# Attention with 16 heads of 64: queries and keys from three float32r products with 256 moving columns, two batches at a time

**Profiler page.** The page is one execution under the profiler, slowest core; times in us unless marked ns, Lnnn a source line. Parts: engine busy times, 40 slices in busy tenths (PEclk is TensorE's granted clock), DMA queues, the critical chain, the costliest instruction groups (busy, mean ns, idle before and its releaser), DMA issues. The chain is left out here.

```text
span 1879.6 us, 47573 instructions
## 1 busy us (share of the span) xinstructions
PE 1597.1 (85%) x14893; PEld 1275.7 (68%) x14893; DVE 1273.3 (68%) x3700; ACT 1044.8 (56%) x3515; POOL 878.7 (47%) x1004
## 2 busy tenths in 40 slices
PE   3884669999999994587499998899949899888999
PEld 1673448888888883577366666688936555556888
DVE  4787876666666664126488888766728899878555
ACT  2452127667767672354387786444437777763443
POOL 2675433333333332554466664333389888822220
PEclk8555559999999997799599999999968999999999
DMA  8441139990000001232000000000000000000000
GB/s 298 108 114 42 50 67 129 128 109 0 0 0 0 0 1 54 59 88 59 14 10 9 10 8 6 1 1 1 1 18 17 17 14 15 11 5 2 14 14 19
DMA packets 144735, 71.11 MB, mean 38 GB/s; under 512 B 62576, under 2 KB 135168, under 8 KB 144224
## 3 DMA queue, kind: packets, MB, share of 16 engines
q1 hardware_dynamic: 142112, 64.38, 17.3%
q0 software_dynamic: 2496, 5.13, 0.8%
HBM read 43.30 MB, written 26.18 MB: 37 GB/s over the span
## 5 line engine op out<-in xcount | busy, mean ns | idle before, releaser
L1331 ACT ACTIVATE a_prob<-psum,a_neg_max 128x128 f32<-128x128 f32 x1024 | 281.9, 423 | 36.3 <-DVE a_neg_max L1110 36.0
L955 ACT ACTIVATE a_prob<-psum,a_neg_max 128x128 f32<-128x128 f32 x512 | 180.8, 379 | 126.6 <-DVE a_neg_max L876 126.6
L1110 DVE TENSOR_REDUCE a_neg_max<-psum 128x4 f32<-128x512 f32 x256 | 164.1, 683 | 76.8 <-PE psum L1235 76.8
L1245 PE MATMUL psum<-ident,a_prob 128*128 128x128 f32 x1024 | 164.8, 285 | 35.0 <-DVE a_probT L1117 25.4
L932 POOL TENSOR_TENSOR a_prob<-a_prob,a_rden 128x512 f32<-128x512 f32 x128 | 130.3, 1036 | 124.7 <-DVE a_rden L914 124.7
L1079 POOL TENSOR_TENSOR a_qk_rstd<-a_qk_var,minus_half 128x32 f32<-128x32 f32 x32 | 173.9, 5435 | 29.6 <-DVE a_normed L1148 28.5
L1245 PEld LDWEIGHTS psum<-ident,a_prob 128*128 128x128 f32 x1024 | 114.7, 144 | 72.9 <-ACT a_prob L1331 34.9
L212 POOL TENSOR_TENSOR a_ln_rstd<-a_ln_var,minus_half 128x1 f32<-128x1 f32 x96 | 52.9, 551 | 219.7 <-DVE a_ln_var L207 219.7
L876 DVE TENSOR_REDUCE a_neg_max<-psum 128x4 f32<-128x512 f32 x128 | 82.5, 686 | 102.5 <-PE psum L791 98.9
L2075 DVE TENSOR_TENSOR mlp_wact<-mlp_act,mlp_choice 128x512 f32<-128x512 f32 x128 | 88.5, 692 | 92.4 <-PE psum L1877 91.9
L1915 ACT ACTIVATE mlp_sil<-psum 128x512 f32<-128x512 f32 x128 | 76.6, 598 | 117.7 <-DVE mlp_act L2068 88.0
(11 more groups left out here) (386 smaller groups left out, 4306.4 us busy)
## 6 DMA issues: line engine op xcount, KB each, us to landing
expert_rows<-a_zeros SPq DMA_DIRECT2D x16, 1088.0 KB, 15.2
m_mb<-running_max_rows SPq DMA_DIRECT2D x32, 256.0 KB, 3.4
f_w<-in_experts SPq DMA_DIRECT2D x64, 64.0 KB, 1.8
a_cv<-in_ctxT SPq DMA_DIRECT2D x64, 64.0 KB, 1.8
mlp_x_slot<-expert_rows SPq DMA_DIRECT2D x46, 64.5 KB, 1.9
mlp_w<-in_f_w1b SPq DMA_DIRECT2D x8, 258.0 KB, 4.3
X<-in_x SPq DMA_DIRECT2D x4, 512.0 KB, 6.3
ctxT<-in_ctxT SPq DMA_DIRECT2D x1, 2048.0 KB, 12.3
```

The lines of the kernel that those rows point to most:

```text
L955: ins = nc.scalar.activation(prob[:, h, odd, i * P:(i + 1) * P], R.bank[2 + odd][:, i * P:(i + 1) * P], ACT.Exp, bias=neg_max[:, odd, i:i ...
L1110: V.tensor_reduce(neg_max[:, q, :], sc, AX.X, ALU.max, negate=True).then_inc(s["maxed"], 1)
L1245: mm = T.transpose(R.bank[TURN_BANK][:, i * P:(i + 1) * P], prob[:, d, q, i * P:(i + 1) * P], R.ident[:, :])
L1331: ins = nc.scalar.activation(prob[:, d, q, i * P:(i + 1) * P], R.bank[2 + q][:, i * P:(i + 1) * P], ACT.Exp, bias=neg_max[:, q, i:i + 1])
```

**Starting point.**

| what | us |
|---|---|
| median of 3 runs (lowest, highest) | 1878.78 (1878.12, 1882.38) |
| the profiled execution's own time, and its span | 1881.35, 1879.6 |
| TensorE matmuls busy in the span | 1597.1 (85%) |
| VectorE, ScalarE, GpSimd busy | 1273.3, 1044.8, 878.7 |
| mean granted TensorE clock over the span | 0.892 of full speed |

**Reference program.**

```python
q = (xn @ w_q).reshape(B, SQ, 16, 64)
k, v = jnp.split(context @ w_kv, 2, axis=-1)
k, v = k.reshape(B, SK, 16, 64), v.reshape(B, SK, 16, 64)
attn = softmax(einsum('bqhd,bkhd->bhqk', q * 64 ** -0.5, k))
out = einsum('bhqk,bkhd->bqhd', attn, v).reshape(B, SQ, 1024)
x = x + (out @ w_out + b_out) * tanh(gate)
```

**Patch.** Queries and keys are projected for two batches together (256 moving columns), each chunk as three float32r products. In each of the four ticks of a pair TensorE makes four chunks: queries in the first two ticks, keys in the last two. ScalarE and GpSimd make the halves of the query and key weights in the block that picks the experts. VectorE makes the halves of `xn` once per pair, GpSimd those of the context (before, VectorE, per batch). The lags of all later stages grow by two ticks, and all 32 batches are written out without a loop. To make room, the values of a batch lie where the query and key weights lay, the feed-forward phase behind uses that memory too, and its `b2` is loaded at the head of that phase instead of with the first loads. The gated feed-forwards use the query halves' memory for their `up` halves.

```diff
@@ phase_l0_ffn, GpSimd and ScalarE
                 nc.gpsimd.tensor_tensor(R.v_half[1][:, :], w, R.v_half[0][:, :].bitcast(F32), ALU.subtract)
+                for n, (w, half) in enumerate(((R.w["l1"]["q"][:, :], R.q_half), (R.w["l1"]["kv"][:, 0:1024], R.k_half))):
+                    pool.wait_ge(s_high, n + 1)
+                    nc.gpsimd.tensor_tensor(half[1][:, :], w, half[0][:, :].bitcast(F32), ALU.subtract)
+            @block.scalar
+            def _(act):
+                R.arrived(act, "l1_q")
+                for w, half in ((R.w["l1"]["q"][:, :], R.q_half), (R.w["l1"]["kv"][:, 0:1024], R.k_half)):
+                    nc.scalar.activation(half[0][:, :], w, ACT.Identity).then_inc(s_high, 1)
@@ phase_l1_xattn
-    NH, HD, HQ = 16, 64, 4
+    NH, HD, HQ, GB = 16, 64, 4, 2
+    CH, L = 4 // GB, 2 * GB
...
+        def values_of(u):
+            return (W["q"][:, :] if u % 2 == 0 else W["kv"][:, 0:1024]).rearrange("p (h e) -> p h e", h=NH)
+        def chunks_of(u, h, half):
+            return divmod((16 // GB) * (u % GB) + CH * (2 * h + half), 8)
...
-                def project(part):
-                    def fn(u, d, h):
-                        w = W["q"] if part == 0 else W["kv"]
-                        rhs = row(R.XNT if part == 0 else R.ctxT, u)
-                        for half in range(2):
...
-                            for i in range(4):
-                                c = 4 * half + i
-                                mm = T.matmul(R.bank[half][:, i * P:(i + 1) * P], w[:, c * P:(c + 1) * P], rhs,
-                                              start=True, stop=True)
-                            mm.then_inc(s[f"qk{half}"], 1)
+                def project(u, d, h):
+                    group, step = u // GB, 2 * u + h
+                    for half in range(2):
+                        part, c0 = chunks_of(u, h, half)
+                        pe.wait_ge(s["ct_split" if part else "x_split"], group + 1)
+                        wait(pe, s["qk_out"], 2 * step - 1 + half)
+                        if h == 1:
+                            wait(pe, s[f"v_out{half}"], u - GB + 1)
+                        for k in range(CH):
+                            c = c0 + k
+                            for n, (i, j) in enumerate(((0, 0), (0, 1), (1, 0))):
+                                rhs = ct_half[i][:, group % 2, :] if part else x_half[i][:, :]
+                                mm = T.matmul(R.bank[half][:, k * GB * P:(k + 1) * GB * P],
+                                              w_half[part][j][:, c * P:(c + 1) * P], rhs, start=n == 0, stop=n == 2)
+                        mm.then_inc(s[f"qk{half}"], 1)
...
                 run_ticks(pe, B, 2, [
-                    (scores, 2), (lambda u, d, h: norm.transpose(pe, u, d), 8, 1), (project(0), 0, 0),
-                    (project(1), 0, 1), (turn_prob, 3), (values, 4), (project_v, 2, 0), (project_out, 6, 1)])
+                    (scores, L), (lambda u, d, h: norm.transpose(pe, u, d), L + 6, 1), (project, 0),
+                    (turn_prob, L + 1), (values, L + 2), (project_v, L, 0), (project_out, L + 4, 1)], head=B)
...
+                def split_x(group):
+                    for half in range(2):
+                        wait(dve, s[f"qk{half}"], 2 * GB * (group - 1) + GB)
+                    x = R.XNT[:, GB * group:GB * (group + 1), :].rearrange("p b t -> p (b t)")
+                    V.tensor_scalar(x_half[0][:, :], x, 1.0, None, ALU.mult).then_inc(s["x_high"], 1)
+                    dve.wait_ge(s["x_high"], group + 1)
+                    V.tensor_tensor(x_half[1][:, :], x, x_half[0][:, :].bitcast(F32), ALU.subtract) \
+                        .then_inc(s["x_split"], 1)
...
-                    (evac_v, 3, 0), (row_max, 2), (evac(0), 0, 0), (evac(1), 0, 1), (residual, 7, 1),
-                    (split_context, 0, 1), (invert, 2), (lambda u, d, h: norm.normalise(dve, u, d), 7, 1)])
+                    (evac_v, L + 1, 0), (row_max, L), (evac, 0), (residual, L + 5, 1), (split_next, 0, 1), (invert, L),
+                    (lambda u, d, h: norm.normalise(dve, u, d), L + 5, 1)], head=B)
...
+                run_ticks(pool, B, 2, [(lambda u, d, h: norm.root(pool, u, d), L + 5, 1), (scale_prob, L),
+                                       (split_context, 0, 0)], head=B)
```

More of the change, by code:

```diff
@@ L624, in phase_l0_ffn @@
         rows = slice(0, B)
-        s_split = m.sem("split")
+        s_split, s_high = m.sem("split"), m.sem("high")
         with nc.Block() as block:
@@ L745, in phase_l1_xattn @@
         norm = NextNorm(nc, m, R, R.bank[7][:, 128:256])
-        ct_half = [m.sb(f"ct_{h}", 2, P, dt=F32R) for h in ("high", "low")]
-        qT, kT = m.sb("qT", 2, 8, P), m.sb("kT", 2, 8, P)
-        vals = m.sb("vals", 2, NH, HD)
+        x_half = [m.sb(f"x_{h}", GB * P, dt=F32R) for h in ("high", "low")]
+        ct_half = [m.sb(f"ct_{h}", 2, GB * P, dt=F32R) for h in ("high", "low")]
+        w_half = (R.q_half, R.k_half)
+        qT, kT = m.sb("qT", 2, 8, GB * P), m.sb("kT", 2, 8, GB * P)
         neg_max, den, rden = m.sb("neg_max", 2, HQ), m.sb("den", 2, HQ), m.sb("rden", 2, HQ)
@@ L753, in phase_l1_xattn @@
         names = ("qk0 qk1 qk_out v0 v1 v_out0 v_out1 scores maxed exped recip scaled ptr ptc pv headsT y res_link bias "
-                 "half halves gate").split()
+                 "x_high x_split ct_high ct_split gate").split()
         s = {n: m.sem(n) for n in names}
@@ L763, in quad, with in_chunks, of_group @@
             return u * 4 + 2 * h + odd
+        def values_of(u):
+            return (W["q"][:, :] if u % 2 == 0 else W["kv"][:, 0:1024]).rearrange("p (h e) -> p h e", h=NH)
+        def chunks_of(u, h, half):
+            return divmod((16 // GB) * (u % GB) + CH * (2 * h + half), 8)
+        def in_chunks(t, group, c):
+            return t[:, group % 2, c:c + CH, :].rearrange("p c t -> p (c t)")
+        def of_group(t, u, *at):
+            return t[(slice(None), u // GB % 2, *at, slice(u % GB * P, u % GB * P + P))]
         with nc.Block() as block:
@@ L784, in scores @@
                     if h == 0:
-                        pe.wait_ge(s["qk_out"], 4 * u + 4)
+                        pe.wait_ge(s["qk_out"], 4 * GB * (u // GB + 1))
                     wait(pe, s["exped"], quad(u, h))
@@ L790, in scores @@
                             r = slice(HD * odd, HD * odd + HD)
-                            mm = T.matmul(R.bank[2 + odd][:, i * P:(i + 1) * P], qT[r, d, c, :], kT[r, d, c, :],
-                                          start=True, stop=True)
+                            at = slice(u % GB * P, u % GB * P + P)
+                            mm = T.matmul(R.bank[2 + odd][:, i * P:(i + 1) * P], qT[r, u // GB % 2, c, at],
+                                          kT[r, u // GB % 2, c, at], start=True, stop=True)
@@ L793, in scores @@
                             if i == HQ - 1:
                                 mm.then_inc(s["scores"], 1)
-                def project(part):
-                    def fn(u, d, h):
-                        w = W["q"] if part == 0 else W["kv"]
-                        rhs = row(R.XNT if part == 0 else R.ctxT, u)
-                        for half in range(2):
[L801 to L805, removed]
-                            for i in range(4):
-                                c = 4 * half + i
-                                mm = T.matmul(R.bank[half][:, i * P:(i + 1) * P], w[:, c * P:(c + 1) * P], rhs,
-                                              start=True, stop=True)
-                            mm.then_inc(s[f"qk{half}"], 1)
-                    return fn
+                def project(u, d, h):
[13 more added lines that the diff above has]
+                        mm.then_inc(s[f"qk{half}"], 1)
@@ L813, in project_v @@
                 def project_v(u, d, h):
-                    pe.wait_ge(s["halves"], u + 1)
+                    pe.wait_ge(s["ct_split"], u // GB + 1)
                     for half in range(2):
-                        queries = 4 * u + 5 + half
-                        pe.wait_ge(s["qk_out"], min(queries, 4 * B) if isinstance(u, int) else queries)
+                        pe.wait_ge(s["qk_out"], min(4 * u + 4 * GB + 1 + half, 4 * B))
                         for n, (i, j) in enumerate(((0, 0), (0, 1), (1, 0))):
-                            mm = T.matmul(R.bank[half][:, :], ct_half[i][:, d, :],
+                            mm = T.matmul(R.bank[half][:, :], of_group(ct_half[i], u),
@@ L841, in values @@
                             mm = T.matmul(R.bank[6][HD * odd:HD * odd + HD, i * P:(i + 1) * P],
-                                          vals[:, d, 2 * (4 * h + i) + odd, :],
+                                          values_of(u)[:, 2 * (4 * h + i) + odd, :],
                                           probT[:, h, odd, i * P:(i + 1) * P], start=True, stop=True)
@@ L866, in evac_v @@
                     wait(dve, s["pv"], 2 * u - 2)
```

(53 more changed lines are left out.)

**Forecast.** The prediction took TensorE to bound the attention phase. Saving 30 us on projections, less 3 us in the expert choice and 4 us for filling and draining, gave 23 us: 1856 us, range 1846 to 1871.

**Outcome.** Change in run time: -1.1%.

| what | kernel before | kernel after |
|---|---|---|
| median, us | 1878.58 (4 runs, 1878.12 to 1882.38) | 1857.88 (4 runs, 1854.97 to 1859.11) |
| ratio | | 0.989, 95% interval 0.9878 to 0.9901 |
| profiled execution's span, us | 1879.6 | 1857.4 |

The kernel is faster by 20.7 us, inside the forecast range and 2 us above the forecast time.

A forecast was written before the change was run, and what follows sets the result against it.

The forecast's parts named there:

- What bounds the phase: Middle of the attention phase: TensorE's matmuls busy all the time, VectorE 64 and ScalarE 70 of 100 us; TensorE savings shorten it.
- The saving on TensorE: Query and key projections: 24 float32r matmuls at 0.118 us, 2.83 us per batch instead of 3.78; about 30 us for 32.
- The strongest way to a slower end: Projections: fixed cost per matmul keeps 256 columns at 0.23 us, 5.5 us per batch, about 1940 us; chance of slower 0.07.
- What is given back in the expert choice: Block that picks the experts: two more GpSimd subtractions of 2.34 us carry GpSimd to about 176.7 us, block grows about 3 us.
- Filling and draining: Attention phase: two further ticks of lag lengthen its filling and draining by about 4 us, about half a tick of idle TensorE.

**Why the prediction was right, and where its terms were off.**

**The main cause.** The kernel is 20.7 us faster (ratio 0.989, interval 0.9878 to 0.9901) because TensorE, busy all of the time in the middle of the attention phase, projects queries and keys in less time: 3.00 us per batch instead of 3.74. Most of that is the three float32r products in place of plain float32 ones. With plain float32 over the same two batches, and all else as in the change, the kernel took 1876.6 us (ratio to the kernel before 0.9982, interval 0.9972 to 0.9991), so the products alone are worth about 17 us. The Trainium skill says on "FP8 and Floating Point Precision", under "TensorE Precision Notes", that true FP32 takes four passes through the array. The traces come near that: a chunk of 256 columns takes two float32 records of about 0.22 us, 0.44 us together, some 3.8 times the 0.117 us of one float32r record; three of those take 0.35 us.

**What bounds the phase: right.** The prediction said that TensorE bounds it, and that what it saves shortens the phase. The phase shortened by 23.6 us, and the saving per batch, 0.74 us times 32, is 23.7. VectorE at 65, ScalarE at 74 and GpSimd at 41 of 100 us did not come to the front.

**The saving on TensorE: right in kind, 30 us forecast and 24 measured.** The step that was mis-sized is the cost of the new products, 24 records at 0.118 us each, 2.83 us per batch. The 0.118 us were taken from 16 float32 records in 1.89 us, start-up of the group included. In the kernel after the records of a group follow each other by 0.117 us, but the first takes 0.22, so 12 take 1.50 us, 24 take 3.00 in two groups. On the other side the keys took 1.85 us, not 1.89 like the queries. Together 0.74 us per batch instead of 0.95.

**Where the saving comes from: partly missed.** The prediction gave all of it to the float32r products. A batch took 13.69 us before, 13.59 with nothing but the loop written out, 13.47 with plain float32 products over two batches, and 12.94 with the three float32r products. So the loop gave 0.10, the pairing 0.12 and the products 0.53 us per batch: 3, 4 and 17 us over 32 batches. The prediction had no term for the loop, in which TensorE showed no idle time; with nothing but the loop written out, the kernel took 1874.79 us (ratio 0.9984, interval 0.997 to 0.9999).

**The strongest way to a slower end: did not come at this width.** It was a fixed cost that keeps a 256-column product at the pace of a 512-column one. At 256 columns none shows: 0.117 us is half of 0.23. At 128 columns one does: cut into products of 128 columns the records keep 0.11 us, and the kernel took 1945.16 us (ratio 1.0342, interval 1.0325 to 1.036). So the three products pay with two batches side by side and lose with one. The Trainium skill, on "TensorE: Matmul & The Clock Gate" under "Back-to-back issue gap", says that the spacing of load and matmul pairs is set by both; the floor fits that, though no run here separates the two.

**What is given back in the expert choice: 3 us forecast, 4.2 measured, by another route.** The forecast was that the block would end with GpSimd, about 3 us later, at about 176.7 us of the span. GpSimd did end at 176.4 us, but VectorE's chain ended later, at 177.5: each of the two new GpSimd subtractions held one small VectorE instruction for 2.26 us instead of 0.15, and 2 x 2.11 is the 4.2 us. The trace of the kernel before held the sign already: one VectorE instruction of that size took 2.20 us there, beside GpSimd's subtraction for the value weights. With the two subtractions moved to where VectorE is not on the path, the block took 6.9 us again and the kernel 1855.55 us, 2.3 less than with the change, though the intervals of the two overlap. The Trainium skill states on "SBUF — State Buffer", under "Who interferes with whom", that only VectorE's and GpSimd's shared ports contend, under an exclusive lock; the trace agrees for the subtractions (2.26 us of VectorE beside 2.33 us of GpSimd), while beside GpSimd's 2.77 us scaling no VectorE instruction took over 0.77 us. That the hold comes from the ports no run here shows.

**Filling and draining: +4 us of idle TensorE forecast, +1.2 measured.** TensorE stood idle for 11.2 us of the attention phase instead of 10.0. The first scores came 2.6 us later, but TensorE works in that time: with the longer lag the projections of one more batch run ahead of them, and are missing behind. The tail was 2.0 us shorter, mostly since TensorE's granted clock had fallen to 0.53 during the last output projection of the kernel before (3.65 us for what took 2.02). The kernels with plain float32 over two batches and with 128 columns also showed a lowered clock there (3.16 and 3.04 us); why it fell in these three traces and not in the others stays open, so this gain is not shown to be an effect of the change.

So the total came within 2 us of the forecast partly by luck, by errors that offset each other. The forecast was 30 - 3 - 4 = 23 us. Measured in the traces, the attention phase gave 23.6 us (24.8 less of busy TensorE, 1.2 more of idle), the expert choice took 4.2 and small shifts took 0.2: the attention phase ends 19.2 us earlier than before. Another 3.0 us came from the phases behind it, which the forecast left out; the two spans differ by 22.2 us and the medians by 20.7.

**What to carry to other kernels.**

Where TensorE is the bound, count records and read their pace at the width that the change will use, in groups of the size that it will use: three float32r products instead of plain float32 saved about a sixth of TensorE's time on them at 256 moving columns (3.00 us per batch against 3.56); at 128 columns they lost. A preparation on GpSimd is not free because GpSimd is idle: look at what VectorE does beside it, and put it where VectorE is not on the path. Read phases apart before giving a total to a cause: here 4 us were lost in one block, and some 3 us moved in phases behind the changed attention, which moved as much with nothing but the loop written out.

**What the runs showed of the hardware.**

- A float32r product took 0.11 us from start to start at 128 columns, 0.117 at 256 and 0.23 at 512, all at full clock. The first of a group of 12 took about 0.1 us more (0.20 to 0.22 at 256 columns).
- Plain float32 records of 256 columns took 0.216 to 0.229 us each, about 3% less per column than those of 128 columns (0.111 to 0.118 with the loop written out).
- A loop of the four engine programs cost TensorE 0.10 us per batch of 13.7 without a gap in its busy time: the same 16 key records took 1.86 us in the loop and 1.78 written out, busy all the while.
- A VectorE instruction on 32 x 6 elements lasted 2.2 to 2.3 us beside a GpSimd subtraction on 128 x 1024, against 0.15 for the same instruction where none ran beside it.
